# Two-layer model on eight cores: weight product first, keys first in a scan step, first attention tile started early

**Trace summary.** The page is one execution under the profiler, slowest core; times in us unless marked ns, Lnnn a source line. Parts: engine busy times, 40 slices in busy tenths (PEclk is TensorE's granted clock), DMA queues, the critical chain, the costliest instruction groups (busy, mean ns, idle before and its releaser), DMA issues.

```text
span 2589.5 us, 58069 instructions; the slowest of 8 cores (2543.2 to 2589.5 us)
## 1 busy us (share of the span) xinstructions
PE 2136.5 (83%) x22280; PEld 1271.5 (49%) x22280; DVE 1422.6 (55%) x1893; ACT 1441.7 (56%) x1917; POOL 314.7 (12%) x199
## 2 busy tenths in 40 slices
PE   2699957778788788864889899983899999999997
PEld 2334425555556555653466666652444444444443
DVE  2488875545555665544455555542455555555552
ACT  5567656676776777756377777760333333333331
POOL 0000003311311313211112122111000000000000
PEclk9988878777887887866999999996999999999998
DMA  7941124565454445468376667666112212122011
GB/s 169 187 131 68 61 87 92 134 156 139 141 166 141 126 125 156 136 172 272 99 255 214 208 211 219 204 223 210 49 42 58 66 41 73 51 53 62 25 41 41
DMA packets 223402, 330.26 MB, mean 128 GB/s; under 512 B 146976, under 2 KB 160672, under 8 KB 215200
## 3 DMA queue, kind: packets, MB, share of 16 engines
q1 hardware_dynamic: 202736, 212.18, 27.8%
q0 software_dynamic: 13488, 64.04, 10.2%
q10 hardware_dynamic: 6912, 50.33, 5.7%
HBM read 260.17 MB, written 84.21 MB: 133 GB/s over the span
## 4 chain that ended last, share of the span: by engine, by line
PE 56%; DVE 17%; issue 11%; ACT 8%; DMA 7%; SPq 0%; DVEq 0%; ACTq 0%; POOL 0%; POOLq 0%
PE banks L2020 9%; PE banks L2007 8%; PE banks L347 7%; PE banks L734 6%; PE banks L1401 5%; PE banks L758 4%; PE banks L1451 2%; PE banks L1479 2%; DMA xt_sb<-xtok 2%; DVE cv_sb L478 2%; DMA s_q<-post_sb 1%; PE banks L1415 1%; PE banks L743 1%; PE banks L747 1%; ACT g_sb L2086 1%
## 5 line engine op out<-in xcount | busy, mean ns | idle before, releaser
L2007 PE MATMUL banks<-gw_sb,xqT_sb 128*128 128x512 fp8e4 x1024 | 244.2, 382 | 19.5 <-ACT g_sb L2086 18.4
L478 DVE SCALAR_TENSOR_TENSOR cv_sb<-pre_sb,convs_sb,cv_sb 128x2048 f32<-128x2048 f32 x96 | 225.7, 2351 | 38.2 <-ACT cv_sb L380 30.0
L2007 PE MATMUL banks<-wgu_sb,xqT_sb 128*128 128x512 fp8e4 x1024 | 241.9, 379 | 0.0
L2020 PE MATMUL banks<-wqv_sb,hT_sb 128*128 128x512 fp8e4 x1024 | 228.4, 382 | 7.3 <-DMA hT_sb<-h_sb 7.3
L2175 DVE SCALAR_TENSOR_TENSOR h_sb<-banks,xs_sb,g_sb 128x512 bf16<-128x512 f32 x128 | 94.7, 749 | 192.3 <-ACT g_sb L2086 87.0
L2086 ACT ACTIVATE g_sb<-banks,xs_sb 128x512 bf16<-128x512 f32 x128 | 84.7, 685 | 183.1 <-PE banks L2007 141.2
L683 POOL TENSOR_TENSOR es_sb<-e_sb,c_strict_sb 128x2048 f32<-128x2048 f32 x16 | 72.2, 4516 | 815.4 <-ACT e_sb L948 815.4
L2007 PEld LDWEIGHTS banks<-gw_sb,xqT_sb 128*128 128x128 bf16 x1024 | 98.1, 98 | 140.2 <-issue 31.2
L2020 PEld LDWEIGHTS banks<-wqv_sb,hT_sb 128*128 128x128 bf16 x1024 | 100.1, 98 | 126.9 <-issue 11.0
L2007 PEld LDWEIGHTS banks<-wgu_sb,xqT_sb 128*128 128x128 bf16 x1024 | 100.3, 98 | 121.0 <-issue 0.5
L1041 DVE TENSOR_TENSOR pl_sb<-pl_sb,banks 128x512 bf16<-128x512 bf16 x128 | 85.5, 683 | 118.9 <-PE banks L734 118.4
(11 more groups left out here) (286 smaller groups left out, 4280.4 us busy)
## 6 DMA issues: line engine op xcount, KB each, us to landing
wf_sb<-wg ACTq DMA_DIRECT2D x16, 1024.0 KB, 7.3
wf_sb<-wu ACTq DMA_DIRECT2D x16, 1024.0 KB, 5.5
wf_sb<-wd ACTq DMA_DIRECT2D x16, 1024.0 KB, 5.1
wr_sb<-wg SPq DMA_DIRECT2D x32, 512.0 KB, 5.0
wr_sb<-wu SPq DMA_DIRECT2D x32, 512.0 KB, 5.1
wr_sb<-wd SPq DMA_DIRECT2D x32, 512.0 KB, 5.0
xt_sb<-xtok SPq DMA_DIRECT2D x16, 512.0 KB, 6.7
s_v<-post_sb SPq DMA_DIRECT2D x16, 512.0 KB, 2.6
```

Source lines behind the costliest of these rows:

```text
L478: V.scalar_tensor_tensor(cv, pre[:, i:i + T], convs_t[:, jj * 4 + i:jj * 4 + i + 1], cv, OP.mult, OP.add).then_inc(*ve.done("cv", jj))
L2007: mm = T_.matmul(pb[bank], xqT_t[c % 2][:, k * 128:(k + 1) * 128], t[:, o:o + 512], start=(k == 0), stop=(k == NCH - 1))
L2020: mm = T_.matmul(pb[4 + half], hT_t[:, k * 128:(k + 1) * 128], td_t[:, o:o + 512], start=(k == 0), stop=(k == 31))
```

**Old kernel.**

| what | value |
|---|---|
| median of 2 runs | 2645.69 us (2572.28 and 2719.11) |
| the profiled execution's own time | 2591.02 us |
| its span on the slowest core (core 5) | 2589.5 us |
| TensorE busy | 2136.5 us, 83% |
| VectorE, ScalarE, GpSimd busy | 55%, 56%, 12% |
| TensorE busy and granted clock, 500 to 900 us | 321.29 of 400 us, 0.81 |
| TensorE busy, 1160 to 1220 us | 6.53 + 8.45 + 8.55 us in three stretches of 20 us |
| TensorE busy, 1740 to 1820 us | 11.39 + 7.12 + 4.10 + 12.27 us in four stretches of 20 us |
| share of the chain that ended last | TensorE 56%, VectorE 17%, issue 11%, ScalarE 8%, DMA 7% |

**Computes.**

```python
# layer 0: gated delta rule with 16 heads (DK 64, DV 128), then a layer norm
k = k - mean(k); q, k = q * rsqrt(sum(q*q)), k * rsqrt(sum(k*k))
def step(S, inp):
    S = S * exp(gt)
    v_new = (vt - einsum('bhk,bhkv->bhv', kt, S)) * bt
    S = S + einsum('bhk,bhv->bhkv', kt, v_new)
    return S, einsum('bhk,bhkv->bhv', qt, S)
o = o * rsqrt(mean(o*o)) * o_norm_w * silu(x @ g_w.T)
x = layernorm(x + (o @ o_proj_w.T) @ out_proj_w.T)
x = layernorm(x + ternary_ffn(x))          # Hadamard, 4 bit rows, ternary weight
# layer 1: attention in a window of 257, then a quantized gated network of 4096
q, k, v = x @ Wq + bq, x @ Wk + bk, x @ Wv + bv
x = layernorm(x + local_attention(q, k, v))
x = layernorm(x + bitlinear(silu(bitlinear(x, w_gate)) * bitlinear(x, w_up), w_down))
```

**Patch.** It lets one 32 KB per partition area ("zone") serve in turn as several tiles of the four stages. With that:

- In the scan, kc (the centred keys) comes ahead of E (the decays) on TensorE and ScalarE, and the keys' reciprocal root comes after the second of E's four exponentials. Level 5 comes ahead of O and KU on TensorE and VectorE. On VectorE the query sum follows the key products. Of the three slots of weight sums on ScalarE one follows level 4, one follows O and one ends the step.
- Wq^T and Wk^T are loaded into the zone during the scan's last two steps. Four folds come at the start of stage cc, four behind the first two ffn weight transposes.
- Tile 0 of the attention is done inside the last steps of stage cc: its loads and scores in step NT, softmax to rounding and transposes in step NT+1. TensorE waits for less before stage at. The down projection's weight is in two halves in different places.

```diff
@@ fills_of: order of the products of a scan step
-        f = [("E", a, i) for i in range(4)] + [("kc", a, i) for i in (0, 1)] if pre else []
+        f = [("kc", a, i) for i in (0, 1)] + [("E", a, i) for i in range(4)] if pre else []
...
+        f += level(5)
         f += [("O", r, i) for i in range(4)] + [("KU", r, i) for i in (0, 1)] if rec else []
-        f += level(5)
@@ ps_sync
+            if l == NT - 1:
+                Y.wait_ge(*stwb.end())
+                Y.wait_ge(*pe("G", NT - 1, 3))
+                Y.dma_start(out=wqT_t, in_=s_wq1t).then_inc(*wcc["wq1t"].done())
+                Y.wait_ge(*ve("M", NT - 1, 3))
+                Y.wait_ge(*st_gate[0].end())
+                Y.wait_ge(*st_gate[1].end())
+                Y.dma_start(out=wkT_t, in_=s_wk1t).then_inc(*wcc["wk1t"].done())
@@ ps_act
+                for i in (0, 1):
+                    S.wait_ge(*pe("kc", a, i))
+                    if i == 0 and l >= 1:
+                        S.wait_ge(*ve("ssq", l - 1))
+                    S.activation(sq_t[:, i * 512:(i + 1) * 512], bank("kc", a, i),
+                                 AF.Square).then_inc(*ac.done("ksq", a))
...
                 for i in range(4):
                     S.wait_ge(*pe("E", a, i))
                     S.activation(e_t[a % 2][:, i * 512:(i + 1) * 512], bank("E", a, i),
                                  AF.Exp).then_inc(*ac.done("out", "E", a, i))
+                    if i == 1:
+                        S.wait_ge(*ve("ssk", a))
+                        S.activation(rk_t[a % 2], ssk_t[a % 2], AF.Ln, bias=1e-6).then_inc(*ac.done())
+                        S.wait_ge(*ac.last())
+                        S.activation(rk_t[a % 2], rk_t[a % 2], AF.Exp, scale=-0.5).then_inc(*ac.done("rk", a))
@@ cc_fills
+        f = [("M", i) for i in range(4)] if s == 0 else []
+        f += [("OT", a)] if A else []
+        f += [("FT", 0), ("FT", 1)] + [("M", i) for i in range(4, 8)] if s == 0 else []
+        f += [("PT", 0)] if s == NT + 1 else []
...
+        f += [("AV", 0)] if s == NT + 1 else []
         f += [("Q", c)] if C else []
+        f += [("SC", 0)] if s == NT else []
+        f += [("XT", 0)] if s == NT + 1 else []
...
-        f += [("M", i) for i in range(4 * s, 4 * s + 4)] if s < 2 else []
@@ cc_sync
+            if s == NT:
+                at_ahead(Y)
             for i in pieces(s):
                 turn(i)
@@ new
+    def at_ahead(Y):
+
+        Y.wait_ge(*PE["cc"]("OP", NT - 1, 1))
+        Y.wait_ge(*VE["cc"]("og", NT - 1))
+        Y.wait_ge(*VE["cc"]("oss", NT - 1))
+        Y.dma_start(out=mask_t, in_=d_mask).then_inc(*ld_mask.done())
+
+        Y.wait_ge(*st_q1(1))
+        for c in (0, 1):
+            Y.wait_ge(*st_x3[c](c))
+            queries(Y, c)
+            rows_x3(Y, c)
+        Y.wait_ge(*st_v1(3))
+        Y.wait_ge(*st_x3f[0](2))
+        Y.wait_ge(*st_x3f[1](3))
+        for kc in range(4):
+            keys(Y, kc)
@@ cc_vector
+            if s == NT + 1:
+                attn_out(V, 0)
+                ln_stats(V, VE["at"], x4_t[0], bst_t[0], mv4_t, ("ln4", 0))
+                x4_norm(V, 0)
+                x4_scale(V, 0)
+                x4_round(V, 0)
@@ at_tensor
-        cc_over(T_)
+        stage_over(T_, "cc")
...
-        for s in range(-1, NT + 1):
+        for s in range(NT + 1):
```

More of the change, by code:

```diff
@@ L839, in ps_tensor @@
                 gate(a, 2)
+            if lev:
+                level(l, 5)
             if rec:
@@ L990, in ps_act @@
                 level(l, 3)
+                level(l, 4)
             if rec:
-                sums(s, 2)
-            if lev:
-                level(l, 4)
+                sums(s, 0)
             if pre:
@@ L1005, in ps_act @@
                                  AF.Copy).then_inc(*ac.done("out", "O", r, i))
+                sums(s, 1)
             if pre:
@@ L1021, in ps_act @@
                                  AF.Copy).then_inc(*ac.done("out", "Y", l, x))
+            if rec:
+                sums(s, 2)
     def ps_vector(V):
@@ L1422, in cc_tensor @@
             A, B, C, D = 0 <= a < NT, 0 <= b < NT, 0 <= c < NT, 0 <= d < NT
+            if s == 0:
+                T_.wait_ge(*wcc["wq1t"].end())
+                T_.wait_ge(*wcc["wk1t"].end())
+                for i in range(4):
+                    fold(i)
             if A:
@@ L1431, in cc_tensor @@
                 ffn_weight(1)
+                for i in range(4, 8):
+                    fold(i)
+            if s == NT + 1:
+                probs(T_, 0)
             if D:
@@ L1897, in program @@
     hm_t = pair(at_es, "hm", 8, F32)
+    x40_t = sb(at_es, "x40", 1024, F32)
+    xq4_t = sb(at_es, "xq4", 1024)
+    xqT0_t = sb(at_es, "xqT0", 1024)
+    y4_t = sb(at_es, "y4", 1024, F32)
+    x4_t = [x40_t] + [sb(at_es, f"x4{i}", 1024, F32) for i in (1, 2)]
+    xqT_t = xqT0_t, sb(at_es, "xqT1", 1024)
+    hy_t = pair(at_es, "hy", 1024, F32)
+    hT_t = sb(at_es, "hT", 4096)
+    r5_t = pair(at_es, "r5", 1024, F32)
+    y_t = pair(at_es, "y", 1024, F32)
     at_es.close()
@@ L1916, in at_sync @@
         cc_over(Y)
-        Y.dma_start(out=mask_t, in_=d_mask).then_inc(*ld_mask.done())
-        for i in range(NT + 4):
+        for i in range(3, NT + 4):
             kc = i
[L1920 to L1924, removed]
-            a = i - 1
[L1926 to L1930, removed]
-                    Y.wait_ge(*ve("r4", a - 2))
-                Y.dma_start(out=x3c_t[a % 2], in_=s_x3[:, a, :]).then_inc(*ld_x3c[a % 2].done(a))
+            if 4 <= kc < NT:
+                Y.wait_ge(*pe("AV", kc - 3, 1))
+                keys(Y, kc)
+            a = i - 1
+            if a < NT:
+                Y.wait_ge(*pe("SC", a - 2))
+                queries(Y, a)
+                Y.wait_ge(*ve("r4", a - 2))
+                rows_x3(Y, a)
             c = i - 4
@@ L1949, in at_pool, with sc_ps, pt_ps, av_ps @@
         G.wait_ge(*st_y[1].end())
+    def sc_ps(a):
+        return pb[6] if a else two("SC", 0)[:, 0:512]
+    def pt_ps(a):
+        return pbb[7] if a else twob("PT", 0)
+    def av_ps(a):
+        return banks[:, 2048:3072] if a else two("AV", 0)
+    def xt_ps(a):
+        return pbb[6] if a else twob("XT", 0)[:, 0:1024]
+    def scores(T_, a):
+        pe, ve, ac = PE["at"], VE["at"], AC["at"]
+        kcs, ms = near(a)
+        T_.wait_ge(*ld_q[a % 2](a))
+        for kc in kcs:
+            T_.wait_ge(*ld_k[kc % 4](kc))
+        if a:
+            T_.wait_ge(*ac("xqT", a - 1))
+        else:
+            two_free(T_, "SC", 0)
+        for ik, kc in enumerate(kcs):
+            for k in range(NCH):
+                mm = T_.matmul(sc_ps(a)[:, ik * 128:(ik + 1) * 128],
+                               qb_t[a % 2][:, k * 128:(k + 1) * 128],
+                               kr_t[kc % 4][:, k * 128:(k + 1) * 128],
+                               start=(k == 0), stop=(k == NCH - 1))
+        mm.then_inc(*pe.done("SC", a))
@@ new lines, in probs, with values @@
+    def probs(T_, a):
+        pe, ve, ac = PE["at"], VE["at"], AC["at"]
+        kcs, ms = near(a)
+        T_.wait_ge(*ac("ex", a))
+        if a:
+            T_.wait_ge(*ve("pT", a - 1))
+        else:
+            two_free(T_, "PT", 0)
+        for ik in range(len(kcs)):
+            mm = T_.transpose(pt_ps(a)[:, ik * 128:(ik + 1) * 128],
+                              p_t[:, ik * 128:(ik + 1) * 128], idb)
+        mm.then_inc(*pe.done("PT", a))
+    def values(T_, a):
+        pe, ve, ac = PE["at"], VE["at"], AC["at"]
+        kcs, ms = near(a)
+        T_.wait_ge(*ve("pT", a))
+        for kc in kcs:
+            T_.wait_ge(*ld_v[kc % 4](kc))
+        for half in range(2):
+            if a >= 3:
+                T_.wait_ge(*ve("r5", a - 3, half))
+            elif a:
+                T_.wait_ge(*ve("r4", a - 1))
+            elif half == 0:
+                two_free(T_, "AV", 0)
+            for ik, kc in enumerate(kcs):
+                mm = T_.matmul(av_ps(a)[:, half * 512:(half + 1) * 512], pT_t[:, ik * 128:(ik + 1) * 128],
+                               vr_t[kc % 4][:, half * 512:(half + 1) * 512],
+                               start=(ik == 0), stop=(ik == len(kcs) - 1))
+            mm.then_inc(*pe.done("AV", a, half))
@@ L2049, in at_tensor, with rstd, exps, rstd_4 @@
             if a < NT:
-                x_transposes(a)
+                x_transposes(T_, a)
             if d >= 0:
                 down(d, 1)
+    def rstd(S, out, var, key):
+        ac = AC["at"]
+        S.activation(out, var, AF.Ln, bias=1e-5).then_inc(*ac.done())
+        S.wait_ge(*ac.last())
+        S.activation(out, out, AF.Exp, scale=-0.5).then_inc(*ac.done(*key))
+    def exps(S, a):
+        pe, ve, ac = PE["at"], VE["at"], AC["at"]
+        kcs, ms = near(a)
+        W = 128 * len(kcs)
+        S.wait_ge(*ve("mx", a))
+        if a:
+            S.wait_ge(*pe("PT", a - 1))
+            S.wait_ge(*ve("r4", a - 1))
+        S.activation(p_t[:, 0:W], sc_t[:, 0:W], AF.Exp, bias=sm_t[:, 0:1],
```

(114 more changed lines are left out.)

252 lines of the change are left out of this document (90 added, 162 removed).

**Effect.** Change in run time: -2.7%.

The changed kernel takes 2509.41 us in the median, the kernel before 2579.27 us. The ratio is 0.973, with a 95% interval of 0.9706 to 0.9753: faster, by about 70 us. The prediction was 2505 us, 2440 to 2575. In some executions of either kernel a die runs at a lower clock and takes longer, as in one of the two behind the first median of 2645.69 us; ratios here are formed without them.

The account below looks back on a forecast made before the run. TensorE, busy 83% of the span, was taken to set the pace by its own order with short waits for vector results. Gains of 105 us less some 20 gave 2591 - 85, near 2505 us, range 2440 to 2575.

Parts of the forecast that it names:

- The weight product: Scan to token stage: eight folds, some 28 us, move into TensorE's hole, 4 MB load during the scan; 25 us gained.
- The first attention tile: Token stage to attention: doing tile 0 inside the last token steps hides most of TensorE's waiting there; 30 us gained.
- The scan: Scan steps: keys first and level 5 ahead of O and KU save 40 to 45 us, the clock about 10 more.
- the first wait: Scan: TensorE's 39.3 us wait for the normalised keys (kh) in 700 us; most should go with keys first.
- The clock: Scan: about 10 us more, as TensorE's granted clock, 0.79 to 0.85, should rise when it idles less.
- The deduction: Whole kernel: some 20 us taken off the 105 us sum for waits that turn up elsewhere.
- The way it might have ended slower: Scan: key square waits on query sum, late O/KU delay QK, 4 us a step; border gains lost; 2640 us; chance 0.10.

**Why the prediction was right in its total and wrong in one term.**

The forecast was 2505 us, as a sum of four terms: 50 to 55 us from the scan, 25 from forming the weight product in the hole between scan and token stage, 30 from doing the first attention tile early, and 20 taken off for waits that would turn up elsewhere. The kernel went from 2579.27 to 2509.41 us (ratio 0.973, 0.9706 to 0.9753). The main cause is the two holes of TensorE at the stage borders, which were filled with work: by the means of the eight cores' traces they gave 48 of 69 us, 46 of them as idle time that went. The reorder of the scan gave 19, and the code ahead of the scan, which is the same, measured 2 less.

- **The weight product.** Its eight parts were to move into a hole in which TensorE waits for a load of scan output. The two stretches in which it used to stand became 11.3 and 14.4 us shorter, 26 in all, against 25 forecast. With the folds alone put back in their old place, and their weights still loaded early, the kernel took 2529.25 us (0.9824), and 7.5 + 13.2 us came back in just these stretches. The mechanism and the size were right; some 5 us of the 26 are not the product's own place.
- **The first attention tile.** 30 us forecast, 22 measured: the stretch went from 116.9 to 94.6 us. With that tile alone put back behind the stage's stores it was 116.7 us again. The mechanism was right and the term somewhat too large: TensorE's wait of 24.2 us for the tile's first load went, but one of 12.4 us for its keys is left. The chain shows SyncE issuing the tile's loads for 23 us ahead of a weight piece that TensorE's work hung on; with that piece loaded first the stretch was 92.8 us, as the tile's own keys then ended last. So the order of these loads was not what limited it.
- **The scan.** This term is the one that was mis-sized: 19 us, not 50 to 55. It counted 40 to 45 us of TensorE's waits that would go, and 10 from a higher clock. The step that failed reads "with keys first most of the first wait should go". The waits of 22.4 us for the last level's product and of 16.1 us for the transposed keys did go, to 0.2 us each. That for the normalised keys fell only from 39.3 to 29.5 us. So 48 us of the listed waits went, but a new one of 31.2 us came up in 12 steps of one core, for the load of the raw keys, and over the 15 steps TensorE's idle time fell by 7 us only (127.6 to 120.2, mean of six cores). In the kernel before, four decay products stood ahead of the one that needs this load, and the wait was 2.5 us. SyncE issues its loads in program order, the key load behind one that waits for the last gate product of the step before, so it went out as the step ended and landed 4.1 to 6.4 us later. With that one load issued earlier, and nothing else changed, the kernel took 2481.42 us (0.965, 0.9622 to 0.9677), and 15 steps took 632.8 us and not 655.3 (before the change 676.6). That is 43.8 us less than before the change, and 22.5 of them had been lost to the place of one load in its queue. The number is near the forecast, but not for its reason: TensorE waited 55.7 us for the normalised keys there, more than the 39.3 before any change, and its idle time fell by 12 us in all (to 116.0). The rest, 32 us (548.1 to 515.8), is busy time, that is, the clock. No run put the keys alone, or the places of ScalarE's weight sums alone, back, so how they share the scan's gain, and which of them took away the wait for the transposed keys, is open.
- **The clock.** 10 us were forecast from a higher granted clock, and 11 came: for the same matmuls TensorE's busy time in the 15 steps fell from 548.1 to 537.4 us (mean of six cores), at a mean granted clock of 0.83 after 0.81. The forecast tied it to less idle time. That does not hold by itself: with only the last level of the solve (level 5) put back in its old place, TensorE idled no longer (116.3 us), but ran at 0.81 again and was busy for 546.3 us.
- **The deduction.** 20 us were taken off for waits that turn up elsewhere. A wait of that kind did turn up, but the 31.2 us for the keys' load are more than was taken off for all three places, and the 20 us had no row behind them. The terms came to 105 us, and 67 were measured. The deduction covered some half of what was missing. Most of the rest was covered by the base: the forecast took its 85 us off the 2591 us of one profiled execution, while the median before is 2579.27 us and the change took 70 us off it. That the total came within 5 us is in part luck.
- **The way it might have ended slower.** With the last level of the solve moved ahead of the recurrence's products (O and KU), the key square might have waited each step on the query's sum, and late O and KU results might have delayed the next products (QK): 4 us a step, 2640 us. (Over 15 steps that is 60 us, and 2591 + 60 would be 2651.) Neither wait is among those of the changed kernel. Another one grew, for a copy that ScalarE makes late in the step (8.3 us after 1.2). With that level alone put back the 15 steps took 662.5 us and not 655.3, so its move does not cost time.

**What to carry to other kernels.**

Before moving an operation to the head of a step, look at when its operand's load is issued, and not only at how long it takes: a load in a queue is as late as the wait of the entry ahead of it. Work that depends on nothing recent, like a product of two weights, is best put where the chain shows a transfer and TensorE idle; its worth can be read beforehand as the time that it takes on the chain, if the hole is that long (here 28 us of product in a hole of 36 us, worth 26). And a forecast from a table of waits should name what ends last once a wait is gone: here 48 us of waits went, and TensorE's idle time fell by 7 us. After such a reorder the busy time of the same matmuls should be read beside the waits, as the larger gain may stand there.

**What the runs showed of the hardware.**

Pauses of about the same length in sum can cost differently, by what runs behind them and at which clock. Here are stretches of one scan step in the changed kernel: start and end, length, busy time of TensorE, its weight loads, VectorE, ScalarE and GpSimd, then the granted clock, DMA share and GB/s.

```profile
703.00:712.00 9.00, 8.90 (x186) 6.22 (x184) 7.41 (x17) 6.59 (x10) 0.00 (x0) 0.97 0.43 149
712.00:724.00 12.00, 6.34 (x76) 4.48 (x76) 4.26 (x7) 9.30 (x15) 0.00 (x0) 0.58 1.01 244
724.00:727.00 3.00, 2.85 (x42) 2.20 (x43) 2.90 (x3) 2.57 (x6) 2.68 (x1) 0.50 0.93 342
728.00:742.00 14.00, 12.19 (x334) 9.39 (x331) 10.86 (x13) 9.64 (x16) 8.91 (x6) 1.00 0.38 70
```

TensorE was busy for 8.9 of 9 us at 0.97, then for about half of 12 us, in which it waited for the keys' load and for kh; in the next 3 us it was busy again but still at 0.50, the lower level of 1.2 GHz, and only behind that at 1.00. The Trainium skill, "TensorE: Matmul & The Clock Gate", section "Part 1: The HAM clock gate", says that the default state is throttled and that activity releases the throttle; the trace agrees, as the clock fell in the stretch with the pauses and rose again behind busy ones. With the key load issued earlier, and nothing else changed, TensorE idled nearly as long in the 15 steps (116.0 beside 120.2 us, mean of six cores), but its mean granted clock was 0.86 and not 0.83, and the same matmuls took 515.8 and not 537.4 us. The decay products took 631 ns in the median with the pause for the load ahead of them and 379 ns without.

SyncE's issues can be slow enough to stand on the chain. The first loads of tile 0 in the changed kernel, in SyncE's timeline (start, duration, line):

```profile
1659.51 2.74 SPq L1962 DMA_DIRECT2D qb_sb<-s_q  x1
1662.30 1.96 SPq L1965 DMA_DIRECT2D x3c_sb<-s_x  x1
1664.36 2.85 SPq L1962 DMA_DIRECT2D qb_sb<-s_q  x1
```

and in the kernel with the weight piece ahead of them:

```profile
1671.08 0.55 SPq L1962 DMA_DIRECT2D qb_sb<-s_q  x1
1671.68 0.45 SPq L1965 DMA_DIRECT2D x3c_sb<-s_x  x1
1672.23 0.99 SPq L1962 DMA_DIRECT2D qb_sb<-s_q  x1
```

The same three issues took 7.55 us in the one and 1.99 us in the other. The reason is open; no run was made for it.
